# An adding scatter whose wait depends on the expert of the tile two back

## The chip, the cores and the metric

The kernel runs on one core of one Trainium2 chip. What is compared is the device time of one execution, in microseconds (us). The core has five engines with their own instruction queues: TensorE (PE in the profile, with its weight loads as PEld), VectorE (DVE), ScalarE (ACT), GpSimd (POOL) and SyncE (SP), which here only issues DMAs. Semaphores order them. An engine's queue is read in order by its sequencer, so an instruction that waits holds up everything behind it on the same engine.

## The reference, cut to what matters

A batch of 2 x 2048 tokens of 256 numbers goes through two residual layers. The first is a normalised, cumulative attention with a gated projection. The second, which the change touches, is a mixture of 16 experts with 4 experts per token, beside a shared expert:

```python
topk_w, topk_idx = jax.lax.top_k(routing_probs, K)             # K = 4 of E = 16
topk_w = topk_w / topk_w.sum(axis=-1, keepdims=True)
combine = (one_hot(topk_idx, E) * topk_w[..., None]).sum(1)
def step(acc, ew):
    w_gu, w_d, cw = ew
    h = silu_mul(x @ w_gu.T, I)                                # I = 176
    return acc + h @ w_d.T * cw[:, None], None
sparse, _ = scan(step, acc0, (expert_gate_up, expert_down, combine.T))
x = x + (shared + sparse)
```

Each token is a row of 4 sums, one per expert that it chose. With the reference's inputs the 16 experts get 498 to 2312 tokens each.

## The kernel before, in words

A first part (to about 710 us of the profiled span) does the dense layers for eight chunks of 512 tokens. For each token and each of its four experts it also writes a copy of the token's row, with its number and its weight, into a list in HBM that belongs to the expert (`listed`). Lists are padded with rows that point at 128 spare rows behind the real sums.

The expert stage then works through 144 tiles of 128 listed rows (`LISTS`), 36 groups of four (`GROUP`), in the order of the experts. With the reference's inputs 134 tiles hold rows (an expert has 4 to 19 of them), and the ten behind them are spare. For a tile, SP fetches the rows (`xg`), PE turns them (L618), multiplies them by the expert's up weights in three partial products (L468), ACT applies silu (L842, tile `eg`), DVE multiplies by the gate and the weight (L1228, tile `eh`), PE turns the hidden values (L638) and multiplies them by the down weights (L468, into `scr`), and ACT copies the result to `ysb` (L856). POOL then sends `ysb` with an indirect DMA that adds its 128 rows to a sum in HBM (L1349). There are two sums, `sum_a` for even tiles and `sum_b` for odd ones; both are read back and added at the end (L453 to L457, L1242).

The order of the work in a group is written out by hand in the list `ORDER` (L369), and every engine walks it: up 0, rows 0, up 1, hidden 0, rows 1, up 2, hidden 1, down 0, up 3, rows 2, hidden 2, down 1, hidden 3, rows 3, down 2, down 3. "rows" there are those of the next group. All engines peel two groups at each end and loop over the 32 between; POOL's loop holds two groups.

An adding scatter reads a row of the sum, adds and writes it back. Two scatters into the same sum that hold the same token would lose an addition, so `send` waits until the scatter two tiles back, the last one into the same sum, has landed (semaphore `sent` of its place in the group). `apart` (L339) first works out the values that are waited for in registers and then waits one semaphore after another. `ysb` has four places: ACT's copy for place j waits at L855 until the scatter four tiles back, from the same place, has landed.

The lists' table is made once, after the last routing step, by a chain of small DVE instructions (`lists_in_use` and `lists_experts`): each raises the semaphore `lists` and waits for its own. The numbers `TABLES_SET` and `LISTS_SET` are how many there are up to two points.

Of the kernel before, what the change touches and what calls it, by code (L numbers as in the profile page):

```python
# [5 lines left out]
F32 = mybir.dt.float32  # L6
# [3 lines left out]
ALU = mybir.AluOpType  # L10
# [17 lines left out]
E = 16  # L28
# [22 lines left out]
LISTS = TOKENS * TOPK // P + E  # L51
# [4 lines left out]
SUMS = 2  # L56
PICKED = TOKENS * TOPK
JOIN = 8
GROUP = 4
GROUPS = LISTS // GROUP  # L60
# [4 lines left out]
RUNS, PEEL = 8, 2  # L65
AHEAD = 11
SPLIT_FIRST = 12
TABLES_SET, LISTS_SET = 11, 15
assert (GROUPS - 2 * PEEL) % RUNS == 0
assert LISTS % GROUP == 0  # L70
KINDS = ["pre", "first", "steady", "tail", "last"]
# [68 lines left out]
def build(nc, x, w1, w_up, w_down, out, xn2_rows, acc, ids, picked):  # L140
# [3 lines left out]
    with ctx:  # L144
        def sb(name, shape, dt, where=ctx):
            return where.enter_context(nc.sbuf_tensor(name, shape, dt))

        def sem(name):
            return ctx.enter_context(nc.semaphore(name))
# [70 lines left out]
        moe = ExitStack()  # L220
# [11 lines left out]
        of_list = sb("of_list", [1, 2, 2, P], mybir.dt.int32, moe)  # L232
        pad_at = sb("pad_at", [1, E], mybir.dt.int32, moe)
        whose = sb("whose", [1, GROUPS], mybir.dt.int32, moe)
        packed = sb("packed", [1, GROUPS], F32, moe)
        em = sb("em", [P, 4, E], F32, moe)
        lots = sb("lots", [P, E, ROWS], F32, moe)
        below = sb("below", [P, 2, 2, E], F32, moe)
        tab = sb("tab", [P, 2, 2], F32, moe)
# [59 lines left out]
        lists = sem("lists")  # L299
# [39 lines left out]
        def apart(eng, *waits):  # L339


            for _, n in waits:
                if not isinstance(n, int):
                    eng.compute_val(n)
            eng.wait_ge(consts, 1)
            for s, n in waits:
                eng.wait_ge(s, n)
# [11 lines left out]
        def tile_done(sems, g, j, back=0):  # L359


            g, j = (g, j - back) if j >= back else (g - 1, j - back + GROUP)
            return (sems[j], g + 1) if not isinstance(g, int) or g >= 0 else None
# [502 lines left out]
        def _(dve):  # L866
            V = nc.vector
# [158 lines left out]
            def note(ins):  # L1026

                nonlocal list_steps
                list_steps += 1
                ins.then_inc(lists, 1)  # L1030
                dve.wait_ge(lists, list_steps)

            def lists_in_use():

                NTOK, NLIST, UPTO, STEP = range(4)
                note(V.tensor_copy(pad_at[:, :], filled[0:1, :]))
                note(V.tensor_tensor(em[:, NTOK, :], filled[:, :], first_slot[:, :], ALU.subtract))
                note(V.tensor_tensor(lots[:, :, :], em[:, NTOK, :].unsqueeze(2).to_broadcast([P, E, ROWS]),
                                     list_start[:, :].unsqueeze(1).to_broadcast([P, E, ROWS]), ALU.is_gt))
                note(V.tensor_reduce(em[:, NLIST, :], lots[:, :, :], AX_X, ALU.add))  # L1040
                note(V.tensor_tensor_scan(em[:, UPTO, :], ones_row[:, 0:E], em[:, NLIST, :], 0.0, ALU.mult, ALU.add))
                note(V.tensor_scalar(em[:, STEP, :], em[:, NLIST, :], float(-P), float(SPAN), ALU.mult, ALU.add))

                over = [P, 2, E]
                note(V.tensor_tensor(below[:, 0, :, :], em[:, UPTO, :].unsqueeze(1).to_broadcast(over),
                                     list_no[:, :].unsqueeze(2).to_broadcast(over), ALU.is_le))
                V.tensor_reduce(tab[:, 0, :], below[:, 0, :, :], AX_X, ALU.add)
                note(V.tensor_tensor(below[:, 1, :, :], below[:, 0, :, :], em[:, STEP, :].unsqueeze(1).to_broadcast(over),
                                     ALU.mult))
                note(V.tensor_reduce(tab[:, 1, :], below[:, 1, :, :], AX_X, ALU.add))  # L1050
                note(V.tensor_scalar(tab[:, 0, :], tab[:, 0, :], float(E - 1), None, ALU.min))
                note(V.tensor_tensor(tab[:, 1, :], tab[:, 1, :], list_row[:, :], ALU.add))
                assert list_steps == TABLES_SET

            def lists_experts():

                dve.wait_ge(lists_t, 1)
                note(V.tensor_copy(of_list[:, :, :, :].rearrange("o w h p -> o (w h p)"), scr[0:1, 0, :]))
                of4 = of_list[:, 0, :, :].rearrange("o h p -> o (h p)")[:, 0:LISTS].rearrange("o (g j) -> o g j", j=GROUP)
                note(V.scalar_tensor_tensor(packed[:, :], of4[:, :, 3], float(E), of4[:, :, 2], ALU.mult, ALU.add))  # L1060
                note(V.scalar_tensor_tensor(packed[:, :], packed[:, :], float(E), of4[:, :, 1], ALU.mult, ALU.add))
                note(V.scalar_tensor_tensor(whose[:, :], packed[:, :], float(E), of4[:, :, 0], ALU.mult, ALU.add))
                assert list_steps == LISTS_SET

            def turn_(turn):
# [7 lines left out]
                if turn.shared and not turn.front:  # L1073
                    route_a(turn)
                    for f in range(ST):
                        shared_products(f)
                        if f == 0:
                            route_b(turn)
                            lists_in_use()
                        else:  # L1080
                            lower_expert(f - 1)
                    lists_experts()
# [163 lines left out]
        def _(pool):  # L1246
# [96 lines left out]
            steps(pool, turn_)  # L1343


            def send(g, at, j):
                free = tile_done(sent, g, j, SUMS)
                apart(pool, tile_done(put_set, g, j), tile_done(y_done, g, j), *([(free[0], free[1] * 16)] if free else []))
                G.indirect_dma_start(out=sums[j % SUMS],  # L1349
                                     out_offset=bass.IndirectOffsetOnAxis(ap=put_now[:, at:at + 1], axis=0),  # L1350
                                     in_=ysb[:, j, :], in_offset=None, compute_op=ALU.add).then_inc(sent[j], 16)

            def group(g, odd, half):
                for what, j in ORDER:
                    if what == "down":
                        send(g, odd * GROUP + j, j)

            pool.wait_ge(acc_out, 16 * CHUNKS)
            pool.wait_ge(zero_out, 16 * (CHUNKS + 1))
            G.memset(ht_hi[64:EHP, :, :].bitcast(F32), 0.0).then_inc(pad_rows, 1)  # L1360
            G.memset(ht_lo[64:EHP, :, :].bitcast(F32), 0.0).then_inc(pad_rows, 1)
            groups(pool, group)

        for s in (pair_full, scr_full, pair_done, act_done, norm1, norm2, mid, routed, sig_done, squares, sq_hi, x_top,
# [39 lines left out]
```

## Time and profile before

| | |
|---|---|
| median of 3 runs | 1127.63 us (1127.12 to 1133.29) |
| profiled execution: its time | 1135.92 us |
| profiled execution: its span | 1133.1 us |
| expert stage in the profiled span | TensorE's first row turn at 740.95 us, its last matmul at 1087.47 us |
| TensorE busy over the whole span | 941.4 us (83%) |
| GpSimd busy over the whole span | 608.6 us (54%) |
| largest shares of the chain of waits | issue 31%, POOL 25%, DMA 23%, PE 10% |
| granted TensorE clock, mean of the span | 0.930 |

The profiled execution is 2.8 us longer than its span and 8.3 us longer than the median of the runs. Engines' busy times leave out register, branch, semaphore and DMA-issuing instructions. An adding scatter is busy on POOL only while its descriptors are made; its data move later, on the DMA engines, and its landing is told by the semaphore. Ends of matmuls are modelled.

### The profile page before, as it was taken

The numbers are of one execution on the slowest core, as the hardware profiler recorded it, in microseconds if no ns is written. First come the engines' busy times: TensorE is split into PE (matmuls) and PEld (weight loads), VectorE is DVE, ScalarE is ACT, GpSimd is POOL, SyncE is SP. The second block draws the span as 40 slices with busy tenths as digits, with TensorE's granted clock in tenths as the row PEclk, the third lists the DMA queues.
The fourth block names the chain that finished last, engine by engine and source line by source line (L and its number), as shares of the span: only waits on it lengthen the run. The fifth ranks groups of instructions, "written<-read, shape, count | busy, mean of one in ns | idle before, by whom it ended". The sixth has DMA issues, their size and how long they took to land.

```text
span 1133.1 us, 20588 instructions
## 1 busy us (share of the span) xinstructions
PE 941.4 (83%) x5544; PEld 814.8 (72%) x5545; DVE 679.0 (60%) x1614; ACT 483.6 (43%) x1023; POOL 608.6 (54%) x479
## 2 busy tenths in 40 slices
PE   3189989989989989989989978189999999999930
PEld 3078878877877876876877756179888888888830
DVE  4765965956957847848848738645444444444423
ACT  3445435335325326327327205345545555554520
POOL 4043348448357447457367374536666666666640
PEclk9599989989989989989989979689999999999975
DMA  7200102102102111111110152947677666666659
GB/s 297 75 1 19 35 9 80 56 10 75 53 21 81 37 36 66 37 47 55 37 56 28 38 199 92 301 102 119 115 118 118 115 116 117 121 115 112 104 114 375
DMA packets 73296, 104.80 MB, mean 92 GB/s; under 512 B 8336, under 2 KB 61712, under 8 KB 72752
## 3 DMA queue, kind: packets, MB, share of 16 engines
q0 software_dynamic: 26928, 37.90, 18.7%
q1 hardware_dynamic: 45184, 62.31, 17.5%
q10 hardware_dynamic: 1152, 4.19, 0.9%
q8 instruction: 17, 0.28, 0.1%
q14 instruction: 15, 0.12, 0.0%
HBM read 49.05 MB, written 55.31 MB: 92 GB/s over the span
## 4 chain that ended last, share of the span: by engine, by line
issue 31%; POOL 25%; DMA 23%; PE 10%; DVE 5%; ACT 2%; SPq 2%; POOLq 1%; DVEq 0%; ACTq 0%
DMA sum_a<-ysb,put_now 11%; POOL hid_lo L1286 9%; PE ring L468 9%; DMA sum_b<-ysb,put_now 8%; POOL listed L1341 8%; POOL res L1334 4%; DMA part<-sum_b 2%; POOL sum_a L1349 2%; POOL sum_b L1349 2%; DMA eraw<-w_down 1%; PE scr L468 1%; DMA wraw<-w 1%; DVE wlo L1011 1%; SPq L457 1%; POOL sc L1321 1%
## 5 line engine op out<-in xcount | busy, mean ns | idle before, releaser
L1286 POOL TENSOR_TENSOR hid_lo<-hid,hid_hi 128x512 fp32r<-128x512 f32 x112 | 160.2, 1438 | 205.5 <-ACT hid_hi L710 205.1
L1228 DVE SCALAR_TENSOR_TENSOR eh<-eg,xg,ring 128x176 f32<-128x176 f32 x144 | 57.2, 397 | 170.9 <-ACT eg L842 164.1
L1349 POOL DMA_INDIRECT sum_a<-ysb,put_now x72 | 111.7, 1552 | 87.4 <-DMA sum_a<-ysb,put_now 44.5
L468 PE MATMUL ring<-y_hi,whi 128*128 128x512 f32 x256 | 109.0, 426 | 50.5 <-DVE hid L934 25.8
L1341 POOL DMA_INDIRECT listed<-xrow,slot_u x128 | 128.9, 1007 | 37.1 <-issue 37.1
L1349 POOL DMA_INDIRECT sum_b<-ysb,put_now x72 | 111.7, 1551 | 56.8 <-DMA sum_b<-ysb,put_now 29.9
L468 PE MATMUL ring<-feat_hi,whi 128*128 128x512 f32 x288 | 117.5, 408 | 17.5 <-DVE hid L934 14.9
L468 PE MATMUL ring<-whi,hid_hi 128*128 128x256 f32 x448 | 127.8, 285 | 1.4 <-POOL hid_lo L1286 1.4
L468 PE MATMUL ring<-wlo,hid_hi 128*128 128x256 f32 x448 | 126.9, 283 | 0.0
L468 PE MATMUL ring<-whi,hid_lo 128*128 128x256 f32 x448 | 126.9, 283 | 0.0
L717 ACT ACTIVATE gate<-ring 128x512 f32<-128x512 f32 x112 | 66.0, 596 | 125.5 <-PE ring L468 125.4
L710 ACT CAST hid_hi<-hid 128x512 fp32r<-128x512 f32 x112 | 69.0, 618 | 108.3 <-DVE hid L934 108.1
L468 PE MATMUL ring<-feat_lo,whi 128*128 128x512 f32 x288 | 114.4, 397 | 0.0
L468 PE MATMUL ring<-feat_hi,wlo 128*128 128x512 f32 x288 | 114.2, 397 | 0.0
L934 DVE TENSOR_TENSOR hid<-gate,ring 128x512 f32<-128x512 f32 x112 | 74.4, 681 | 59.3 <-ACT gate L717 34.6
L468 PE MATMUL ring<-y_lo,whi 128*128 128x512 f32 x256 | 106.5, 416 | 0.0
L468 PE MATMUL ring<-y_hi,wlo 128*128 128x512 f32 x256 | 106.3, 415 | 0.0
L468 PE MATMUL ring<-ew_hi,xt_hi 128*128 x288 | 100.6, 349 | 4.6 <-issue 3.5
L468 PEld LDWEIGHTS ring<-y_hi,whi 128*128 128x128 f32 x256 | 51.8, 202 | 65.1 <-DVE hid L934 29.6
L856 ACT COPY ysb<-scr 128x256 f32<-128x256 f32 x144 | 53.6, 372 | 103.0 <-PE scr L468 49.7
L468 PE MATMUL scr<-ew_hi,ht_hi 96*128 x288 | 91.6, 318 | 5.8 <-DVE ht_lo L1236 5.5
L468 PE MATMUL ring<-ew_lo,xt_hi 128*128 x288 | 93.6, 325 | 0.0
(195 smaller groups left out, 2422.1 us busy)
## 6 DMA issues: line engine op xcount, KB each, us to landing
xg<-listed SPq DMA_DIRECT2D x144, 144.0 KB, 2.8
eraw<-w_up SPq DMA_DIRECT2D x16, 352.0 KB, 7.0
xin<-x SPq DMA_DIRECT2D x8, 512.0 KB, 3.5
sum_b<-padrow SPq DMA_DIRECT2D x8, 512.0 KB, 3.8
sum_a<-x SPq DMA_DIRECT2D x8, 512.0 KB, 3.0
part<-sum_a SPq DMA_DIRECT2D x8, 512.0 KB, 12.1
part<-sum_b SPq DMA_DIRECT2D x8, 512.0 KB, 13.6
out<-part ACTq DMA_DIRECT2D x8, 512.0 KB, 6.7
```

The costliest lines, as they stand in the source:

```text
L457: sp.dma_start(part[:, n, i, :], s[0:TOKENS, :].rearrange("(p i n) d -> i p (n d)", p=P, i=JOIN)[i]).then_inc(part_in[i], 16)
L468: mm = pe.matmul(out, lhs[a], rhs[b], start=first and n == 0, stop=last and n == 2)
L710: nc.scalar.copy(hid_hi[:, f, :], hid[:, every.index(event) % 2, :]).then_inc(*hid_top.did(turn, event))
L717: nc.scalar.activation(gate[:, i % 2, :], ring[:, slot_of(turn, event), 1, :], ACT.Silu).then_inc(*silu.did(turn, event))
L856: nc.scalar.copy(ysb[:, j, :], scr[:, b, 0:D]).then_inc(y_done[j], 1)
L934: V.tensor_tensor(hid[:, i % 2, :], gate[:, i % 2, :], ring[:, slot_of(turn, event), 0, :], ALU.mult).then_inc(*pair_done.did(turn, event))
L1011: V.tensor_tensor(wlo[:, a:b], wraw[:, a:b], whi[:, a:b].bitcast(F32), ALU.subtract).then_inc(wlo_done, 1)
L1228: V.scalar_tensor_tensor(eh[:, b, :], eg[:, b, :], xg[:, odd * GROUP + j, bass.ds(expert + WCOL, 1)], ring[:, 1, b, EI:2 * EI], ALU.mult, ...
L1286: G.tensor_tensor(hid_lo[:, f, :], hid[:, silu.events[turn.kind].index(event) % 2, :], hid_hi[:, f, :].bitcast(F32), ALU.subtract).then_in ...
L1334: i = G.tensor_scalar(res[:, t, :], xin[:, t, :], sc1[:, 7, t:t + 1], sc1[:, 2, t:t + 1], ALU.mult, ALU.subtract)
L1341: G.indirect_dma_start(out=listed, out_offset=bass.IndirectOffsetOnAxis(ap=slot_u[:, i:i + 1], axis=0), in_=xrow[:, i // TOPK, :], in_offs ...
L1349: G.indirect_dma_start(out=sums[j % SUMS], out_offset=bass.IndirectOffsetOnAxis(ap=put_now[:, at:at + 1], axis=0), in_=ysb[:, j, :], in_of ...
```

## The change

Beside the expert of each tile, DVE now writes a flag: 1 where the tile two back belongs to another expert, where there is none, or where the tile is spare. Two tiles of one expert never hold the same token, since a token stands in an expert's list once. The four flags of a group are packed into one number (`others`). In the loop POOL loads this number once a group, takes the tile's bit out of it in registers and adds it to the value that is waited for. With the bit set the wait is the one of before. With the bit clear it is for one round less of the same semaphore, that is for the scatter six tiles back. The eight tiles peeled at each end keep the wait of before. The clamp of spare tiles to expert 15 moves behind the flags.

```diff
-TABLES_SET, LISTS_SET = 11, 15
+TABLES_SET, LISTS_SET = 10, 22
...
+        other = sb("other", [1, LISTS], F32, moe)
+        others = sb("others", [1, GROUPS], mybir.dt.int32, moe)
...
-                note(V.tensor_scalar(tab[:, 0, :], tab[:, 0, :], float(E - 1), None, ALU.min))
...
+                flat = of_list[:, 0, :, :].rearrange("o h p -> o (h p)")
+                note(V.memset(other[:, 0:2], 1.0))
+                note(V.tensor_tensor(other[:, 2:LISTS], flat[:, 2:LISTS], flat[:, 0:LISTS - 2], ALU.not_equal))
+                note(V.scalar_tensor_tensor(other[:, :], flat[:, 0:LISTS], float(E), other[:, :], ALU.is_ge, ALU.max))
+                note(V.tensor_scalar(flat, flat, float(E - 1), None, ALU.min))
...
+                by4 = other[:, :].rearrange("o (g j) -> o g j", j=GROUP)
+                note(V.scalar_tensor_tensor(packed[:, :], by4[:, :, 3], 2.0, by4[:, :, 2], ALU.mult, ALU.add))
+                note(V.scalar_tensor_tensor(packed[:, :], packed[:, :], 2.0, by4[:, :, 1], ALU.mult, ALU.add))
+                note(V.scalar_tensor_tensor(packed[:, :], packed[:, :], 2.0, by4[:, :, 0], ALU.mult, ALU.add))
+                note(V.tensor_copy(others[:, :], packed[:, :]))
...
-            def send(g, at, j):
+            def send(g, at, j, differ):
+
                 free = tile_done(sent, g, j, SUMS)
+                if differ is not None:
+                    back = g if j >= SUMS else g - 1
+                    free = (free[0], (differ // 2 ** j) % 2 + back)
                 apart(pool, tile_done(put_set, g, j), tile_done(y_done, g, j), *([(free[0], free[1] * 16)] if free else []))
...
             def group(g, odd, half):
+                differ = None if isinstance(g, int) else pool.value_load(others[0:1, bass.ds(g, 1)], min_val=0, max_val=15)
                 for what, j in ORDER:
                     if what == "down":
-                        send(g, odd * GROUP + j, j)
-
+                        send(g, odd * GROUP + j, j, differ)
+
+            pool.wait_ge(lists, LISTS_SET)
```

POOL, the first group in the body of the loop, before (REGISTER_ALU works out a value to wait for; the names in brackets are the semaphores waited for):

```order
L353 UNCONDITIONAL_BRANCH
L353 ISA
L1349 DMA sum_a<-ysb,put_now 4224x256 [waits y_done0,sent2,put_set0,consts]
L1349 DMA sum_b<-ysb,put_now 4224x256 [waits y_done1,sent3,put_set1,consts]
L344 REGISTER_ALU
L1349 DMA sum_a<-ysb,put_now 4224x256 [waits y_done2,sent0,put_set2,consts]
L1349 DMA sum_b<-ysb,put_now 4224x256 [waits y_done3,sent1,put_set3,consts]
```

The same place now (lines 17 further down; L1369 is the load of the packed flags and its register work, L346 is `compute_val` in `apart`):

```order
L355 UNCONDITIONAL_BRANCH
L355 ISA
L1369 TENSOR_LOAD others
L1369 ISA x2
L346 ISA
L1364 DMA sum_a<-ysb,put_now 4224x256 [waits y_done0,sent2,put_set0,consts]
L346 ISA
L1364 DMA sum_b<-ysb,put_now 4224x256 [waits y_done1,sent3,put_set1,consts]
L346 ISA
L1364 DMA sum_a<-ysb,put_now 4224x256 [waits y_done2,sent0,put_set2,consts]
L346 ISA
L1364 DMA sum_b<-ysb,put_now 4224x256 [waits y_done3,sent1,put_set3,consts]
```

The scatters wait for the same semaphores in the same order; a load a group and register work ahead of each scatter have come in, all of them ahead of the waits.

DVE at the end of the table of lists, before (`sig` and `x` are steps of the shared expert that stand behind the table on the same engine):

```order
L1058 CAST of_list<-scr 1x512 [waits lists_t]
L1060 SCALAR_TENSOR_TENSOR packed<-of_list 1x36 [waits lists]
L1061 SCALAR_TENSOR_TENSOR packed<-packed,of_list 1x36 [waits lists]
L1062 SCALAR_TENSOR_TENSOR whose<-packed,of_list 1x36 [waits lists]
L1128 TENSOR_SCALAR sig<-sig 128x4 [waits logit_out,lists]
```

And now:

```order
L1059 CAST of_list<-scr 1x512 [waits lists_t]
L1061 MEMSET other 1x2 [waits lists]
L1062 TENSOR_TENSOR other<-of_list 1x142 [waits lists]
L1063 SCALAR_TENSOR_TENSOR other<-of_list,other 1x144 [waits lists]
L1064 TENSOR_SCALAR of_list<-of_list 1x256 [waits lists]
L1066 SCALAR_TENSOR_TENSOR packed<-of_list 1x36 [waits lists]
L1067 SCALAR_TENSOR_TENSOR packed<-packed,of_list 1x36 [waits lists]
L1068 SCALAR_TENSOR_TENSOR whose<-packed,of_list 1x36 [waits lists]
L1070 SCALAR_TENSOR_TENSOR packed<-other 1x36 [waits lists]
L1071 SCALAR_TENSOR_TENSOR packed<-packed,other 1x36 [waits lists]
L1072 SCALAR_TENSOR_TENSOR packed<-packed,other 1x36 [waits lists]
L1073 CAST others<-packed 1x36 [waits lists]
```

Eight instructions have come in ahead of `sig`; one, the clamp at L1051, has gone from `lists_in_use`.

## Rows read from the trace of the kernel before

**Rows 1.** Busy time by engine in the expert stage, with clock and DMA share.

```profile
core 0: us, PE busy (x) PEld busy (x) DVE busy (x) ACT busy (x) POOL busy (x), PEclk, DMA share, GB/s
741.00:1090.00 349.00, 327.26 (x2300) 302.80 (x2300) 164.28 (x575) 177.78 (x574) 219.11 (x142) 0.99 0.67 112
```

**Rows 2.** Who waited for whom in that stage: us in total, times, longest.

```profile
ACT ysb L856 <- DMA sum_b<-ysb,put_now: 47.0, 32, 2.6
...
PE ring L638 <- DVE eh L1228: 9.0, 18, 1.5
...
PE scr L468 <- DVE ht_lo L1236: 5.5, 34, 0.2
PE ring L468 <- issue: 3.5, 5, 0.9
```

**Rows 3.** Instructions of all engines around 908 us: start, duration, [idle before].

```profile
907.84 0.37 ACT L856 COPY ysb<-scr 128x256 f32<-128x256 f32 x1 [2.17 <-DMA sum_b<-ysb,put_now]
...
909.03 0.42 PE L638 MATMUL ring<-ident,eh 128*88 128x128 f32 x2 [1.13 <-DVE eh L1228]
```

**Rows 4.** POOL's scatters, two stretches of the timeline.

```profile
819.24 1.55 POOL L1349 DMA_INDIRECT sum_a<-ysb,put_now  x1 [1.99 <-DMA sum_a<-ysb,put_now]
821.10 1.55 POOL L1349 DMA_INDIRECT sum_b<-ysb,put_now  x1 [0.30 <-issue]
...
930.54 1.55 POOL L1349 DMA_INDIRECT sum_a<-ysb,put_now  x1 [0.83 <-DMA sum_a<-ysb,put_now]
932.79 1.55 POOL L1349 DMA_INDIRECT sum_b<-ysb,put_now  x1 [0.70 <-issue]
```

**Rows 5.** The chain of waits: a scatter from its start to its landing, us.

```profile
821.10 4.68 DMA sum_b<-ysb,put_now
...
925.94 3.83 DMA sum_a<-ysb,put_now
```

**Rows 6.** Issues of DMAs: scatters into `sum_a`, median from start to landing, us.

```profile
sum_a<-ysb,put_now POOLq DMA_INDIRECT x72, 4.0
```

**Rows 7.** PE's first matmul of "down 2" in groups 0, 3, 5 and 34.

```profile
752.11 0.38 PE L468 MATMUL scr<-ew_hi,ht_hi 96*128 x1 [0.16 <-DVE ht_lo L1236]
...
780.38 0.38 PE L468 MATMUL scr<-ew_hi,ht_hi 96*128 x1 [0.16 <-DVE ht_lo L1236]
...
798.38 0.38 PE L468 MATMUL scr<-ew_hi,ht_hi 96*128 x1 [0.17 <-DVE ht_lo L1236]
...
1077.41 0.38 PE L468 MATMUL scr<-ew_hi,ht_hi 96*128 x1 [0.16 <-DVE ht_lo L1236]
```

**Rows 8.** The stage's end: PE's last matmul, ACT's copies, POOL's last scatter.

```profile
1087.47 0.28 PE L468 MATMUL scr<-ew_hi,ht_lo 96*128 x1
...
1085.38 0.37 ACT L856 COPY ysb<-scr 128x256 f32<-128x256 f32 x1 [0.35 <-PE scr L468]
...
1088.94 0.37 ACT L856 COPY ysb<-scr 128x256 f32<-128x256 f32 x1 [1.72 <-DMA sum_b<-ysb,put_now]
...
1094.08 1.55 POOL L1349 DMA_INDIRECT sum_b<-ysb,put_now  x1 [0.98 <-DMA sum_b<-ysb,put_now]
```

**Rows 9.** DVE's timeline around the table of lists.

```profile
709.37 1.03 DVE L1060 SCALAR_TENSOR_TENSOR packed<-of_list 1x36 f32<-1x36 int32 x1
710.43 0.21 DVE L1061 SCALAR_TENSOR_TENSOR packed<-packed,of_list 1x36 f32<-1x36 f32 x1
...
710.92 0.17 DVE L1128 TENSOR_SCALAR sig<-sig 128x4 f32<-128x4 f32 x1
...
713.18 0.88 DVE L1134 SCALAR_TENSOR_TENSOR x<-ring,sig,x 128x256 f32<-128x256 f32 x2 [0.48 <-PE ring L468]
```

**Rows 10.** SP's issue of the last chunk's sum, which waits for DVE's last `x`.

```profile
716.19 0.53 SPq L406 DMA_DIRECT2D sum_a<-x  x1
```

**Rows 11.** DVE's own loads of a table entry: duration ns min/median/max.

```profile
L1217 DVEq FUSED_REGOPS  x256: 57/190/210, 743.1 to 1083.5; - x128
L1217 DVEq TENSOR_LOAD <-of_list x144: 297/305/697, 742.5 to 1083.1; - x144
```

## The prediction

> **What bounds the kernel now.** The change acts in the expert stage alone, so I read that stage first. By the busy times TensorE works 327.3 of 349.0 us at full clock (share 0.99), GpSimd 219, and the DMA engines are 0.67 busy [rows 1]: it looks like a TensorE stage with some 6% lost. The waits say where. TensorE's own idle time is 9.0 us behind `eh` (18 times), 5.5 us behind `ht_lo` (34 times, once a group) and 3.5 us of "issue" (5 times, where a loop begins or turns) [rows 2]. ACT waits 47.0 us for landings of scatters into `sum_b` [rows 2]. One case shows how the two belong together [rows 3]: ACT's copy to `ysb` sits until a scatter four tiles back has landed (2.17 us idle), the next tile's silu stands behind that copy on ACT, DVE's `eh` behind the silu, and TensorE's hidden turn comes 1.13 us late.
>
> Why does that scatter land late? POOL's chain. From the start of a scatter to its landing are 3.83 to 4.68 us [rows 5], median 4.0 [rows 6]; the landing at 925.94 + 3.83 = 929.77 is followed by the next start into the same sum at 930.54 [rows 4, 5], 0.77 us of sequencer work. So one sum takes two tiles' time per 4.0 + 0.77 = 4.77 us, and a group of four costs POOL 9.54 us however fast TensorE is.
>
> What TensorE wants for a group is read from its own period. The first matmul of "down 2" has a short gap in each group, which marks it. From group 3 to group 5, early in the stage, where POOL has not yet fallen behind, the marks are 780.38 and 798.38: 9.00 us a group. From group 0 to group 34 they are 752.11 and 1077.41: 325.30 us for 34 groups, 9.57 us a group [rows 7]. The mean is POOL's 9.54 and not TensorE's 9.00: the landing of the scatter two back sets the stage's pace.
>
> **The wait that goes.** With 16 experts in order the owner changes 15 times, two tiles each, so at most 30 of the 134 used tiles still wait for the scatter two back, beside the spare tiles and the eight peeled at each end. All the others wait for the scatter six back, some 13 us old, which has landed. POOL then needs 1.55 us a scatter plus the least gap, 0.30 [rows 4]: 1.85 a tile, 7.4 a group, under TensorE's 9.00. At a change of expert POOL falls back by up to 0.5 us (9.54 against 9.00 a group) and makes it up within a tile or two.
>
> ACT's wait for its place in `ysb` goes with it. The worst place is the fourth: "down 2" and "down 3" follow each other, so POOL begins that scatter up to 1.9 us after the copy; it lands 4.0 to 4.7 later, and the place is wanted 9.0 us after the last copy. Some 2.4 us are to spare.
>
> TensorE is next. Floor: 34 x 9.00 = 306.0, plus the loop's 3.5 us of issue, plus what the profile hides at these five places. (Ends of matmuls are modelled, and a stop shorter than about 0.17 us does not show as idle: the matmuls of "up" start every 0.16 us and are drawn longer, so each visible stop is about 0.17 short.) 5 x 0.17 = 0.9 makes 310.4. The `ht_lo` stops are inside the 9.00. Gain: 325.3 - 310.4 = **14.9 us**. The lower bound is the idle time alone that hangs on the scatters, 9.0 [rows 2]; I take 14.9, because the two marked groups were measured and not modelled.
>
> **The end of the stage.** TensorE ends at 1087.47 + 0.28 = 1087.75 and the last scatter starts at 1094.08, 6.33 us later, because POOL is behind: its last copy waited 1.72 us for a place [rows 8]. These tiles are peeled and keep the full wait. Without the backlog the scatter two before the last, whose copy ends at 1085.38 + 0.37, starts at about 1086.9 (its own partner two back holds it to that), and the last one 3.83 + 0.77 later: 1091.5, 3.75 behind TensorE. Gain **2.6 us**. Bounds: nothing if POOL is as far behind as now, 5.1 if the last could start 1.2 us after TensorE.
>
> **What is added.** On DVE eight small instructions stand ahead of `sig`. The nearest rows are 0.21 us (0.25 from start to start) and 1.03 us, for the same kind of instruction [rows 9]: 2.0 to 8.5 us, and I take 2.0, since only the first one after the cast was slow. Behind them stand `sig`, the last four steps of `x` and, on SP's queue, the store that waits for them at 716.19, with the last expert weights behind it [rows 10]. From `sig` at 710.92 the DVE work to the last `x` is 0.2 + 0.88 + 0.88, so it would end at 712.9 plus the delay, against 716.19: 3.3 us are covered by SP's own issuing, and 2.0 cost nothing. At 8.5 the weights would come 5.2 us late. The clamp that goes ahead of it is one such instruction, 0.2 us at most; I leave it out.
>
> On POOL a load of `others` with its register work comes in each group, and register work ahead of each scatter. POOL has no such load in this trace; DVE's take 0.30 us (0.70 the longest) and 0.19 for the registers [rows 11]. The sequencer runs ahead of the engine: the scatter at 821.10 starts 0.30 us after the one before ends [rows 4], though its sequencing alone is 0.7. So up to 0.85 us lies under the 1.55 us of the running scatter, and the load falls between the fourth scatter and the next group's first, some 2 us of slack. Taken as zero; bounds 0 and, if it never runs ahead, the slower rival below. POOL's new wait for the table holds up nothing: the table is done before 716 us, and POOL's first scatter starts at 750.
>
> **The sum** is 14.9 + 2.6 = 17.5 us, against the profiled execution's 1135.92: 1118.4. That execution is 8.3 us above the median of the runs. If its surplus lies elsewhere, the median falls by the same 17.5, to 1110.1. If the whole surplus is slow landings in this stage, only 9.2 are left to gain and the time is 1118.4. I take a point between, **1113 us**, and keep 1108 to 1119 as this case's own range.
>
> **Rivals.**
> - *The stall is only partly the scatters'.* The runs without the profiler may have landings nearer 3.83 than 4.0; then POOL's group is 9.2 against 9.0, and 34 x 0.2 = 7 us bound the gain. For it: the 8.3 us between the profile and the runs. Against: 4.68 us landings and 32 waits. With 3 to 6 us gained the time is 1122 to 1125. Chance 0.14.
> - *The landing grows.* Two scatters are now in flight into one sum. The scatter at 821.10, 1.85 us behind its forerunner, took 4.68 us instead of 4.0 [rows 4 to 6]. The Trainium skill ("DMA: Bandwidth & Descriptors", Issuing engines are not separate DMA queues) says that DMAs of all issuers run on the same 16 engines and interleave, so a second scatter would be paid for in landing time; the 4.68 agrees in sign, by 0.7 us. It decides only if landings pass 7 us: ACT then waits for its place again, and near 8 the stage is back at 9.57 a group, 1127. Against: the engines are only 0.67 busy [rows 1] and would be 0.71. Chance 0.06.
> - *The flags do not clear,* or hardly: 1127. Against: 15 changes at most. Chance 0.03.
> - *Slower: POOL's sequencer no longer runs ahead,* because the awaited value now hangs on a load and a chain of register steps. A scatter then costs 1.55 + 0.77 + 0.19 + (0.30 + 0.19) / 4 = 2.63 us in a row, against 2.39 now (9.57 / 4); over the 128 looped tiles 31 us, 1159. It decides from 2.39 us on, that is, once more than 0.8 of the 1.08 us of sequencing lies bare; part of it gives 1130 to 1159. Against: the 0.30 us gap, in a queue that already has register work. The Trainium skill (the same page, Latency and other measured facts) gives a load into a register a floor of about 600 ns. DVE's loads here, 0.30 us, do not agree; with 0.6 the rival would be 0.08 us a tile worse and the forecast unchanged. Chance 0.05.
>
> **How the numbers follow.** The forecast has 0.72. About 0.5% (5.6 us) is what a measurement of this kernel can tell from no change. Faster by more: 0.72 and a third of the first rival, 0.77. Within: the rest of the first (0.09), most of the second (0.05) and the third (0.03), 0.17. Slower: 0.06. The range reaches from the whole sum, with some landings better than thought, 1107, to the first rival's end, 1125.
>
> **What would show it.** ACT's wait for `sum_b` falls from 47 us to a few; the hidden turn's 9.0 us behind `eh` go; the mark of "down 2" comes every 9.0 us; most of POOL's gaps end with `put_now` or `ysb` and not with a landing; the last scatter starts 3 to 4 us after TensorE's end. Wrong would be: gaps on POOL with "issue" well over 0.3 us between a copy and its scatter, landings over 6 us, or a period still near 9.5.

## The result, and the profile after

| | before | changed |
|---|---|---|
| first comparison, median | 1128.48 us (1127.12 to 1133.29) | 1118.04 us (1115.47 to 1119.61) |
| ratio, 95% interval | | 0.9889 [0.9859, 0.9919] |
| second comparison (e5 below), median | 1131.75 us | 1117.49 us |
| ratio, 95% interval | | 0.9874 [0.9843, 0.9905] |
| profiled execution (span) | 1135.92 us (1133.1) | 1119.61 us (1117.5) |
| first "up" matmul to start of the last scatter | 350.95 us | 337.41 us |

The kernel became faster by 1.1 to 1.3%. The profiled executions differ by 16.3 us, the expert stage in them by 13.5 us. Of the other 2.8 us, 1.8 lie ahead of the stage, where e2 shows two runs of one kernel to differ by 5.6; the remaining 0.9 lie behind the last scatter and outside the span.

I read the profile after in the order of the prediction. First the window of the stage and its waits (columns as in [rows 1] and [rows 2]; the stage ends 14 us earlier, so the window does too):

```profile
741.00:1076.00 335.00, 324.55 (x2296) 303.34 (x2296) 163.29 (x573) 177.49 (x572) 220.37 (x142) 0.99 0.69 117
```

```profile
ACT ysb L858 <- PE scr L470: 66.3, 143, 0.7
POOL sum_a L1364 <- DMA sum_a<-ysb,put_now: 48.8, 55, 1.9
POOL sum_a L1364 <- ACT ysb L858: 32.5, 7, 20.8
POOL sum_b L1364 <- DMA sum_b<-ysb,put_now: 18.2, 26, 1.2
...
PE scr L470 <- DVE ht_lo L1247: 4.0, 24, 0.2
PE ring L470 <- issue: 3.6, 5, 0.8
...
PEld ring L640 <- DVE eh L1239: 0.5, 2, 0.3
```

ACT's 47.0 us behind landings and the hidden turn's 9.0 us behind `eh` [rows 2] are gone (0.5 us of weight loads behind `eh` remain); all copies but one wait for TensorE. TensorE's own idle time is the `ht_lo` stops and the loop. POOL's lines still name landings, and here the list misleads. One group in POOL's timeline, and ACT's copies beside it, show why:

```profile
896.48 1.55 POOL L1364 DMA_INDIRECT sum_a<-ysb,put_now  x1 [0.46 <-DMA sum_a<-ysb,put_now]
898.53 1.55 POOL L1364 DMA_INDIRECT sum_b<-ysb,put_now  x1 [0.50 <-DMA sum_b<-ysb,put_now]
900.38 1.55 POOL L1364 DMA_INDIRECT sum_a<-ysb,put_now  x1 [0.30 <-DMA sum_a<-ysb,put_now]
902.24 1.55 POOL L1364 DMA_INDIRECT sum_b<-ysb,put_now  x1 [0.31 <-issue]
905.43 1.55 POOL L1364 DMA_INDIRECT sum_a<-ysb,put_now  x1 [1.64 <-DMA sum_a<-ysb,put_now]
```

```profile
895.25 0.37 ACT L858 COPY ysb<-scr 128x256 f32<-128x256 f32 x1 [0.42 <-PE scr L470]
897.30 0.37 ACT L858 COPY ysb<-scr 128x256 f32<-128x256 f32 x1 [0.29 <-PE scr L470]
...
904.21 0.37 ACT L858 COPY ysb<-scr 128x256 f32<-128x256 f32 x1 [0.50 <-PE scr L470]
```

The scatters at 896.48, 898.53 and 905.43 start 0.86, 0.86 and 0.85 us after their own copy's end (895.62, 897.67, 904.58), and the one at 900.38 starts 1.85 us after its forerunner. Had they waited for the scatter two back, 902.24 could not stand 3.71 us behind 898.53: a landing alone takes 3.8 us and the sequencer 0.77 more. Over all 144 tiles, the median from the copy's end to the scatter's start fell from 4.22 to 1.15 us; 53 scatters stand 0.80 to 0.86 us behind their copy and 52 more start at the 0.30 us gap behind their forerunner. That leaves 39, for which the peeled tiles (16) and the changes of expert (at most 30) are enough.

TensorE's marks of "down 2" in groups 0 and 34, as in [rows 7]:

```profile
751.03 0.38 PE L470 MATMUL scr<-ew_hi,ht_hi 96*128 x1 [0.17 <-DVE ht_lo L1247]
...
1063.92 0.38 PE L470 MATMUL scr<-ew_hi,ht_hi 96*128 x1 [0.17 <-DVE ht_lo L1247]
```

They are 312.89 us apart, 9.20 us a group, instead of 325.30. Most groups without a turn of the loop take about 8.97 us (counted from "down 0" to "down 0"), but nine of them take 9.12 to 9.31. TensorE's queue loads the group's four expert numbers (`whose`) into a register once a group. In eight of the nine this load took 0.53 to 0.75 us; in 20 of the other 25 groups up to the last mark it took 0.30 to 0.34, in five 0.41 to 0.53. All loads (duration in ns, min/median/max), in before and in the changed kernel:

```profile
L660 PEldq TENSOR_LOAD <-whose x36: 297/306/499, 741.4 to 1074.9; - x36
```

```profile
L662 PEldq TENSOR_LOAD <-whose x36: 297/310/752, 739.6 to 1061.4; - x36
```

The longest is 0.51 us in e1, which has the same instructions and the old waits, and 0.73 in e5. That points to the scatters' new timing and not to the added instructions; what slows the load is not shown.

The chain of waits agrees that TensorE sets the pace now. Here it is from 820 us on, the stretch of [rows 5] (start, us, what); the scatters have left it and come back only at the stage's end, from 1062 us on:

```profile
821.88 0.96 PE ring L470 x6
823.28 0.81 PE scr L470 x6
824.60 1.73 PE scr L470 x12
826.33 0.96 PE ring L470 x6
```

The end of the stage, with [rows 8]: TensorE's last matmul ends at 1073.98 + 0.29 = 1074.27, and the last scatter starts 4.45 us later instead of 6.33:

```profile
1073.98 0.29 PE L470 MATMUL scr<-ew_hi,ht_lo 96*128 x1
```

```profile
1073.59 1.55 POOL L1364 DMA_INDIRECT sum_b<-ysb,put_now  x1 [0.56 <-issue]
...
1078.71 1.55 POOL L1364 DMA_INDIRECT sum_b<-ysb,put_now  x1 [1.15 <-DMA sum_b<-ysb,put_now]
```

And the added work. DVE's table with `sig` behind it ([rows 9]), SP's store ([rows 10]), POOL's load and register work (the line's operations, duration in ns, min/median/max, as in [rows 11]):

```profile
709.22 0.99 DVE L1062 TENSOR_TENSOR other<-of_list 1x142 f32<-1x142 int32 x1
...
712.57 0.17 DVE L1139 TENSOR_SCALAR sig<-sig 128x4 f32<-128x4 f32 x1
```

```profile
716.10 0.45 SPq L408 DMA_DIRECT2D sum_a<-x  x1
```

```profile
L1369 POOLq FUSED_REGOPS  x48: 42/153/189, 766.6 to 1049.5; - x48
L1369 POOLq TENSOR_LOAD <-others x32: 285/302/555, 766.1 to 1049.2; - x32
```

`sig` is 1.65 us later than before and the store is not (716.10 against 716.19). The loads have a median of 0.30 us; 25 of the 32 lie wholly under a running scatter and the others about half or more, and back-to-back scatters still follow at 1.85 us.

### The profile page after: what moved, and what is told of

The parts are those of the page before. It is cut to its first block, busy times and chain, and to the rows that moved or that the text cites. A ratio compares the mean times of both kernels' runs of the same rounds, so it can differ in the third digit from the quotient of the medians.

```text
span 1117.5 us, 20788 instructions
## 1 busy us (share of the span) xinstructions
PE 940.1 (84%) x5544; PEld 815.5 (73%) x5545; DVE 680.4 (61%) x1621; ACT 484.3 (43%) x1023; POOL 609.6 (55%) x480
## 4 chain that ended last, share of the span: by engine, by line
PE 33%; issue 28%; POOL 23%; DVE 7%; DMA 5%; ACT 2%; SPq 1%; POOLq 0%; DVEq 0%; ACTq 0%
PE ring L470 20%; POOL hid_lo L1297 9%; PE scr L470 9%; POOL listed L1352 8%; POOL res L1345 4%; DMA part<-sum_b 2%; PE ring L640 2%; PE ring L620 2%; DMA eraw<-w_down 1%; DMA sum_b<-ysb,put_now 1%; DVE eh L1239 1%; DVE xt_lo L1217 1%; DVE ht_lo L1247 1%; ACT eg L844 1%; DVE wlo L1013 1%
## 5 line engine op out<-in xcount | busy, mean ns | idle before, releaser
L470 PE MATMUL ring<-ew_hi,xt_lo 128*128 x288 | 93.7, 325 | 0.0
```

What stands on the lines that cost most here:

```text
L470: mm = pe.matmul(out, lhs[a], rhs[b], start=first and n == 0, stop=last and n == 2)
```

## The experiments

**e1, all flags set.** The changed kernel with every piece of added work, and every tile told to wait for the scatter two back:

```diff
-note(V.scalar_tensor_tensor(other[:, :], flat[:, 0:LISTS], float(E), other[:, :], ALU.is_ge, ALU.max))
+note(V.scalar_tensor_tensor(other[:, :], flat[:, 0:LISTS], 0.0, other[:, :], ALU.is_ge, ALU.max))
```

> The changed kernel with every flag set to 1, so that the load, the register work and the eight DVE instructions stay and only the relief of the wait is gone. Theory (the relief of the scatter's wait is the whole gain, the added work is hidden): the time of before again, ratio to before 1.000 within 0.5%; the group's period back at 9.5 to 9.6 us; the last scatter about 6 us behind TensorE. Rival (part of the gain comes from elsewhere, such as the earlier start of the stage or the order of the code): the ratio stays under 0.995. Second rival (the added work costs something that the relief hides): over 1.005.

Measured: 1132.93 us, ratio to before 1.0019 [0.9990, 1.0047]. The gain is gone, and the waits of before are back (stage, waits as in [rows 2], then the first and the last scatter):

```profile
ACT ysb L858 <- DMA sum_b<-ysb,put_now: 45.7, 33, 2.3
...
PE ring L640 <- DVE eh L1239: 8.0, 17, 1.4
```

```profile
744.53 1.62 POOL L1364 DMA_INDIRECT sum_a<-ysb,put_now  x1 [21.03 <-ACT ysb L858]
...
1084.95 1.55 POOL L1364 DMA_INDIRECT sum_b<-ysb,put_now  x1 [1.00 <-DMA sum_b<-ysb,put_now]
```

340.42 us for 143 steps are 2.38 us a scatter, against (1094.08 - 750.60) / 143 = 2.40 before. So the gain comes from clear flags, and the table, the load and the register work cost nothing that can be measured: by the interval, between 1.1 us less and 5.3 us more than before. (In its one profile TensorE's marks of groups 0 and 34 are 322.40 us apart, 9.48 a group, 2.9 us less in all than in the first profile of before; the medians do not show that, and it is not explained.) It also rules out the rival of the sequencer that doesn't run ahead, at its price of 2.63 us a scatter: with the same register-dependent waits the pace is what it was.

**e2, the kernel before once more**, to see where its first profile's 8 us above the median lay.

> The kernel before, unchanged, for a second trace of it. If the scatter chain's own length varies from run to run, as the distance between the profiled execution and the median suggests, the period of a group differs from 9.57 us and the median landing from 4.0 us, and the span with them: at a landing of 3.9 us the period would be 9.34 and the stage some 8 us shorter. If the surplus of the first profile lay outside the stage, the period is again 9.57 and the dense part is shorter.

Measured, in one run: 1130.53 us, span 1127.7. First "up" matmul of the stage, then the last scatter:

```profile
737.54 0.66 PE L468 MATMUL ring<-ew_hi,xt_hi 128*128 x1 [1.08 <-DVE xt_lo L1206]
```

```profile
1088.49 1.55 POOL L1349 DMA_INDIRECT sum_b<-ysb,put_now  x1 [0.41 <-issue]
```

1088.49 - 737.54 = 350.95 us, to the hundredth the length of the first profile (743.13 to 1094.08). Between these two profiles the stage is not what varied; its start is, by 5.6 us. Ahead of it the granted clock differs: from 100 to 200 us it is 0.97 in the first profile and 1.00 here (the last three numbers of a window are clock, DMA share, GB/s), before and e2:

```profile
100.00:200.00 100.00, 92.64 (x482) 75.97 (x481) 70.83 (x142) 48.89 (x70) 53.31 (x43) 0.97 0.11 40
```

```profile
100.00:200.00 100.00, 92.58 (x493) 76.09 (x492) 73.55 (x145) 50.17 (x72) 54.93 (x44) 1.00 0.13 45
```

**e3, eight places for `ysb`** in the kernel before, so that ACT's wait goes and POOL's stays:

```diff
-        ysb = sb("ysb", [P, GROUP, D], F32, moe)
+        ysb = sb("ysb", [P, 2 * GROUP, D], F32, moe)
...
-                            act.wait_ge(sent[j], 16 * g)
-                        nc.scalar.copy(ysb[:, j, :], scr[:, b, 0:D]).then_inc(y_done[j], 1)
+                            act.wait_ge(sent[j], 16 * (g - 1))
+                        nc.scalar.copy(ysb[:, odd * GROUP + j, :], scr[:, b, 0:D]).then_inc(y_done[j], 1)
...
-                                     in_=ysb[:, j, :], in_offset=None, compute_op=ALU.add).then_inc(sent[j], 16)
+                                     in_=ysb[:, at, :], in_offset=None, compute_op=ALU.add).then_inc(sent[j], 16)
```

(In both engines the wait starts from group 2, and DVE, which fills `put_now`, waits for the same landing.)

> The kernel before with eight places of ysb in place of four; the wait for the scatter two back stays, ACT waits for the scatter eight back, and DVE waits for it before it writes the list of rows anew. Theory (POOL's chain of scatters sets the pace, and ACT's wait is only how TensorE comes to feel it): TensorE's gaps behind eh go in the first half of the stage, as it can run four tiles further ahead, and the end does not move: the scatters still come 2.4 us apart, ratio 0.998 to 1.002. Rival (ACT's wait for a place of ysb, which holds up the silu, is the bound): the gaps go and the time with them, ratio 0.988 to 0.992.

Measured: 1131.92 us, ratio 0.9987 [0.9964, 1.0011]. The waits of the stage:

```profile
ACT ysb L856 <- PE scr L468: 68.5, 140, 1.9
POOL sum_b L1351 <- DMA sum_b<-ysb,put_now: 45.4, 42, 2.1
...
PEld ring L638 <- DVE eh L1228: 3.4, 18, 0.4
```

ACT waits for a landing only three times, 1.8 us in all; TensorE's last matmul ends at 1081.04 instead of 1087.75, and yet the last scatter starts at 1092.83, 342.14 us after the first: 2.39 us each. TensorE ran ahead and the stage did not end sooner. ACT's 47 us were a symptom; POOL's chain of landings is the bound, which is what the prediction's 9.54 us a group said.

**e4, the wait one back instead of two**, in the kernel before, to measure the chain by itself:

```diff
-                free = tile_done(sent, g, j, SUMS)
+                free = tile_done(sent, g, j, 1)
```

> The kernel before with the wait for the scatter one back in place of two: every scatter waits for the landing of the one before it. Theory (a scatter costs its landing, 4.0 us, and 0.77 us of sequencer work, in a row): 4.7 to 4.8 us from scatter to scatter, 143 x (4.75 - 2.40) = 336 us more, 1464 us. Rival (the scatters' pace is set by POOL's descriptor work or by the load on the DMA engines, and a landing alone is quicker than beside another): 3.9 us a scatter or less, 1340 us or less.

Measured, in one run: 1452.13 us. Four of POOL's scatters in the middle:

```profile
1083.90 1.55 POOL L1349 DMA_INDIRECT sum_a<-ysb,put_now  x1 [3.01 <-DMA sum_b<-ysb,put_now]
1088.60 1.55 POOL L1349 DMA_INDIRECT sum_b<-ysb,put_now  x1 [3.15 <-DMA sum_a<-ysb,put_now]
1093.21 1.55 POOL L1349 DMA_INDIRECT sum_a<-ysb,put_now  x1 [3.06 <-DMA sum_b<-ysb,put_now]
1097.74 1.55 POOL L1349 DMA_INDIRECT sum_b<-ysb,put_now  x1 [2.98 <-DMA sum_a<-ysb,put_now]
```

From 749.99 to 1410.34 they stand 4.62 us apart: a landing of 3.8 us and 0.8 of sequencer work for every scatter. The chain's price was read right, 4.62 against 4.7 to 4.8. Alone, a landing is about 0.1 us shorter than with two in flight: the median is 3.79 us here, and 3.84 to 3.92 in before, e1, e2 and e3.

**e5, the changed kernel once more**, in five rounds, to pin the size.

> The changed kernel, unchanged, against the kernel before in five rounds. The profiled executions differ by 16.3 us and the first medians by 10.4. Theory: the stage's pace gives 12.4 us and its end 1.9, and nothing takes them back, so a ratio of 0.9875 (some 14 us). Rival: the profiled execution of before was a slow one and part of the 12.4 was its own, so 0.991 (10 us). Groups of scatters should again stand 9.0 to 9.2 us apart, and the last scatter should start some 4.4 us behind TensorE's last matmul.

Measured: ratio 0.9874 [0.9843, 0.9905], 14.3 us between the medians. The last scatter starts 4.41 us behind TensorE, and 336.55 us after the stage's first "up" matmul; four scatters take 9.18 us. The theory's number held. The runs of a kernel spread over some 9 to 14 us, and the mean granted clock recorded with each run goes with it. Sorted by that clock, the 30 runs of before that were made beside experiments and the 10 of the changed kernel compare so: below 0.931, 1134.9 us (8 runs) and 1121.3 (3); from 0.931 to 0.934, 1132.0 (10) and 1118.1 (3); above, 1129.0 (12) and 1115.7 (4), all of them means. The change is worth 13.3 to 13.9 us in each.

**e6, a loop of 16 groups**, the changed kernel with half as many turns of the loop, since what is left of TensorE's idle time stands there:

```diff
-RUNS, PEEL = 8, 2
+RUNS, PEEL = 16, 2
```

> The changed kernel with the loop of the expert stage written out over 16 groups instead of 8, so two turns of it instead of four. With POOL out of the way TensorE sets the pace, and a group in which its loop turns takes about 1 us longer than its neighbours. Theory: two turns fewer give 2 us, a ratio of 0.998 to the changed kernel, and two long groups fewer in TensorE's marks. Rival: the code that a turn brings in is twice as long, the turn takes 2 us instead of 1, and nothing is gained. By the page's old bound, POOL's chain, nothing would be gained either, but then the marks would stand 9.5 us apart.

Measured: 1120.11 us, ratio to before 0.9890 [0.9857, 0.9923], so no faster than the changed kernel. The stage is 340.66 us long, 3.3 more. TensorE where the loop turns, in the changed kernel and here, then the granted clock around that turn here (columns as in [rows 1]), and the profile's line of DMAs that bring in instructions (packets, MB, share), in the changed kernel and here:

```profile
909.32 0.42 PE L470 MATMUL ring<-ew_hi,xt_hi 128*128 x1 [0.81 <-issue]
```

```profile
912.35 0.66 PE L470 MATMUL ring<-ew_hi,xt_hi 128*128 x1 [5.34 <-issue]
912.81 0.49 PE L470 MATMUL ring<-ew_lo,xt_hi 128*128 x1
913.10 0.49 PE L470 MATMUL ring<-ew_hi,xt_lo 128*128 x1
```

```profile
909.10:915.80 6.70, 3.45 (x12) 3.38 (x13) 0.75 (x3) 0.69 (x2) 1.77 (x2) 0.50 0.38 44
```

```profile
q8 instruction: 18, 0.29, 0.1%
```

```profile
q8 instruction: 36, 0.59, 0.2%
```

Two turns went, and their groups fell from 10.01 and 10.30 us to 8.97 and 9.30. The one turn in the middle has a group of 16.23 us, 7.3 more than a plain one of 8.97. The stop is 5.34 us of that. Most of the rest is the clock: while TensorE stood still, from 907.0 us on, its granted clock fell from 1.00 to 0.50, the lower of its two levels (1.2 GHz). The "up" matmuls behind the stop start 0.29 us apart; behind the 0.81 us stop of the changed kernel they start 0.16 us apart, at a clock of 1.00. Half speed from 912.35 to 915.8 costs some 1.7 us, an estimate from these rows. The rival was right in kind, and the turn dearer than its 2 us. That the stop is the loading of code is argued from the doubled instruction packets; no run separates it.

**e7, twenty more instructions in the table**, the changed kernel, to test the cover of 3.3 us:

```diff
+                for _ in range(20):
+                    note(V.tensor_scalar(other[:, 0:2], other[:, 0:2], 0.0, 1.0, ALU.mult, ALU.add))
                 note(V.tensor_scalar(flat, flat, float(E - 1), None, ALU.min))
```

> The changed kernel with 20 more small instructions in DVE's work on the table of lists, ahead of sig, each about 0.25 us from start to start, so 5.0 us; with the change's own 1.65 us sig is then 6.6 us later than in the kernel before. Theory of the cover: 3.3 us of it are hidden under SP's own issuing, the last chunk's store is issued some 3.4 us later than now, the expert stage starts as much later, and the time rises by about 3.4 us, a ratio of 1.003 to the changed kernel. Rival: DVE's table is on the path as a whole, and the 5.0 us show in full, 1.0045. Second rival: the last expert weights are waited for by nobody at once, and nothing is lost, 1.000.

Measured: ratio to before 0.9871 [0.9841, 0.9902], as e5's: nothing lost that shows. The intervals reach 0.3% to either side, so the medians alone would hardly tell the theory's 3.4 us from nothing; the profile can. DVE from the cast of the lists to `sig`, then SP's store, then the stage's first "up" matmul:

```profile
702.27 0.67 DVE L1059 CAST of_list<-scr 1x512 int32<-1x512 f32 x1
...
704.45 4.38 DVE L1065 TENSOR_SCALAR other<-other 1x2 f32<-1x2 f32 x20
...
710.92 0.17 DVE L1141 TENSOR_SCALAR sig<-sig 128x4 f32<-128x4 f32 x1
```

```profile
712.81 0.40 SPq L408 DMA_DIRECT2D sum_a<-x  x1
```

```profile
735.46 0.66 PE L470 MATMUL ring<-ew_hi,xt_hi 128*128 x1 [1.08 <-DVE xt_lo L1219]
```

Counted from the cast (702.27 here, 708.66 in before, 708.40 in the changed kernel), `sig` comes 2.26, 4.17 and 8.65 us behind it in before, changed and e7, the store 7.53, 7.70 and 10.54, the stage 34.47, 32.90 and 33.19. So of 8.65 - 2.26 = 6.39 us of delay the store took 3.01: a cover of 3.4 us, where the prediction had 3.3. But of the store's 2.84 us over the changed kernel only 0.29 reached the stage. SP's issues from the store to the last expert weights took 5.8 us here and 7.3 in the changed kernel, which is 1.5 of the difference; the other 1.0 was not traced. The second rival, nothing lost, held; the theory's last step did not.

## Why the prediction was right, and by how much its terms were off

- **The bound** was read right: POOL's wait for the landing two back, not TensorE and not ACT's places (e1, e3, e4).
- **The stage's pace, 14.9 us forecast, 12.4 measured** (325.30 to 312.89). The mechanism held and the floor was too low. The forecast 310.4 is 34 x 9.00 plus 4.4 for the loop. Counted by the first matmul of "down 0", a plain group takes 8.97 us, and the five groups where the loop begins, turns or ends take 9.64 to 10.30, together 5.4 more than five plain ones. Nine others take 9.12 to 9.31, together 2.3 more; with 34 x 8.97 = 305.0 that is 312.7 of the 312.9. In eight of these nine TensorE's load of the expert numbers was slow, as shown above. The sum had no term for either, and two marked groups of the kernel before were too few to price all 34.
- **The end, 2.6 forecast, 1.9 measured** (6.33 to 4.45). The order of events was as forecast. The scatter two before the last starts 0.68 us ahead of TensorE's end, where the forecast had 0.85, and its landing and the sequencer took 4.34 + 0.78 instead of 3.83 + 0.77.
- **The added work at nothing** held (e1), and the cover on DVE was sized right (e7). DVE's eight instructions took 1.91 us from the cast to `sig`, 2.0 forecast, and only the first one behind the cast was slow (0.99 us), as the prediction assumed. POOL's load has a median of 0.30 us, as on DVE. The Trainium skill ("DMA: Bandwidth & Descriptors", Latency and other measured facts) gives such a load a floor of about 600 ns; all 32 here are below that, 555 ns the longest.
- **The sum**: 17.5 us forecast; pace and end together 14.3 measured, 13.5 in the stage as a whole, 13 to 14 in the runs. The 0.75 us between the first two is the stage's first group, up to its mark: 9.73 us, 8.98 before. The changed kernel's stage began earlier, but in both profiles the granted clock stayed at its lower level until 746.2 us; it averages 0.75 there, 0.82 before. The profiled executions differ by 16.3 because the changed one's stage also began 1.83 us earlier (741.30 against 743.13), and it had 0.7 us less outside its span (2.11 against 2.82) and 0.2 less behind the last scatter. The earlier start was not traced to the change.
- **From the profile to the median.** Three errors lie between 1113 and the measured 1118.04. The gain was 3 to 4 us too big. The median of three runs from which the gain was taken off, 1127.63, was a low draw: 30 later runs have a median of 1132.0, 4.4 more. Both made the forecast too low. Against them stand the 2.9 us that the prediction added to its 1110.1 for a profile with slow landings; e2 points the other way, to a surplus outside the stage, and that these 2.9 us brought the forecast closer is luck. With 1132.0 and the measured 14 us the time is 1118. The measured time lies in the likeliest case's own range, 1108 to 1119.
- **The signs.** ACT's wait and the gaps behind `eh` went as named. Not quite as named were the marks (9.20 us, not 9.0) and the last scatter (4.45 us behind TensorE, not 3 to 4). The sign that most of POOL's gaps end with `put_now` or `ysb` failed in the list of waits, which names landings that were no longer waited for.
- **The rivals.** *Landing grows*: the median of the 36 landings that the trace shows is 3.92 us, as of the 108 in before (3.92; into `sum_a` alone 4.0 [rows 6]), the longest 5.81, and ACT never waited for a place. The rule of the Trainium skill ("DMA: Bandwidth & Descriptors", Issuing engines are not separate DMA queues) that DMAs share the engines and interleave has no visible price in this median, at a DMA share of 0.69. *Only partly the scatters'*: the medians of e5 fell by 14.3 us, as much as pace and end in the profile, so no. *Flags that do not clear*: 105 of 144 scatters follow their copy or their forerunner at once, against 22 in before. *The sequencer that does not run ahead*: e1 and the 1.85 us steps exclude it.

## What to carry to other kernels

Where a wait list names a patient engine (ACT, 47 us) behind transfers, look for the chain that sets when those transfers start; e3 removed nearly the whole visible wait and gained nothing that could be measured, the change relaxed the chain's own order and gained 13 to 14 us. Keep what still orders the rest, too: at a change of expert the flag makes a tile wait for the scatter two back, and it is ACT's wait for one of the four places of `ysb` that keeps it behind the scatter four back; with e3's eight places the flags alone would not. Price the new bound over all periods that the trace has, loop turns included, not over the best two. And take the size of a small gain from a stretch that the change touches, or from runs of equal granted clock, not from two profiled totals.

## What was not expected of the hardware

- The granted clock ahead of the stage differs from run to run of one program: 0.95 as a mean from 100 to 700 us in the first profile of before, 0.96 in e2, 0.97 in e7, whose stage began at 743.13, 737.54 and 735.46 us. From 760 to 1060 us, in the stage, it is 1.00 in each of them, the higher of its two levels.
- A loop turn of TensorE's queue makes its group 1.0 to 1.3 us longer with a body of 8 groups. With one of 16 groups the one turn stopped it for 5.34 us, its granted clock fell from 1.00 to 0.50 meanwhile, and the group was 7.3 us longer (e6).
- TensorE's load of one number into a register, 0.30 us as a rule, took 0.63 to 0.75 us in seven groups of the changed kernel, and these groups were 0.15 to 0.34 us longer than a plain one.
- A 0.30 us load a group and 0.16 us of register work a scatter did not widen the 0.30 us gap between scatters that stand back to back: POOL's sequencer did them while the scatter before was running (25 of the 32 loads wholly).
